# One root for the first group's memory, sums among the dummy matmuls, conv's turn one chunk later, and three statistics of the second group moved forward

### What does this kernel compute?

```python
# x (4, 2048, 512), ctx (4, 77, 512)
mem = layernorm(x)                                # eps 1e-5
comp = conv1d(mem[:, 1024:][:, :77], conv_w, stride 4) + conv_b
x = x + concat([mem[:, :1024][:, comp_len:], comp, mem[:, 1024:][:, 77:], ctx], axis=1)

def quantize(W):
    gamma = mean(abs(W))
    return clip(round(W / (gamma + 1e-5)), -1, 1)

h = relu(layernorm(x) @ quantize(W1).T + b1)      # 512 -> 2048
x = x + h @ quantize(W2).T + b2                   # 2048 -> 512
```

### Which lines change?

It has four parts. The memory statistics of the first group's four tiles get one root and one inverse, where tile 0 had its own ahead of the other three. Three of W1's early sums run on TensorE between the dummies, behind the waits for the additions, and the dummies behind the root are two instead of six. The total of W2's sizes and the turn of conv's rows follow chunk 12 of layer 1 instead of chunk 11 (ScalarE's copy of them follows chunk 13 instead of 12). The statistics of three of the four memory tiles of the second group are taken in VectorE's chunks 12 to 14 of layer 1 instead of behind it, and the root of all four comes two rounded chunks earlier in ScalarE's order.

```diff
--- before.py
+++ after.py
@@ -58,15 +58,17 @@
 OVER_AT = 8
 SIGN_SIZE = 0.5
 WARM_ROWS = 6
-W1_EARLY_SUMS = 3
+WARM_ROOT = 2
 W1_LAST_SUMS = (3, 4, 5, 7, 6, 8)
 W1_LAST_WARM = (2, 2, 6, 4, 2, 1)
 WARM_FIRST = 4
 W1_FIRST_CUTS = ((0, 1), (1, 2), (2, CD))
-CONV_TURN_AT = 11
+CONV_TURN_AT = 12
 W2_ROUND_AFTER = (13, 15)
 B2_SPREAD_AT = 12
 OVER_PARTS = 3
+EARLY_STATS = 3
+EARLY_AT = 12
 OVER_ADDED = 8
 TILE_ORDER = (2, 3, 0, 1)
 WQ_LEAD = 5
@@ -469,8 +471,7 @@
             act.wait_ge(eps_made, 1)
 
             nc.scalar.activation(std[:, 0, CONV:CONV + 1], eps[:, :], ACT.Sqrt)
-            root(0, 0, 1, 1)
-            root(0, 1, T, T)
+            root(0, 0, T, T)
             for j in range(3):
                 abs_sum_w1(j)
             root(1, 0, T, 2 * T)
@@ -496,7 +497,7 @@
                     round_w2(W2_ROUND_AFTER.index(c))
             for c in range(len(W2_ROUND_AFTER), CF):
                 round_w2(c)
-                if c == 5:
+                if c == 3:
                     root(0, T, 2 * T, 3 * T + 1)
                 if c == 13:
                     for t in range(T):
@@ -742,11 +743,10 @@
                                                       ALU.add)
 
             dve.wait_ge(chain_loaded[0], DMA)
-            variance(0, 0, stats(0, 0, memory(0, 0)))
+            first = stats(0, 0, memory(0, 0))
             link(nc.vector.tensor_scalar(b1_over[:, :], b1, -B1_CAP, 0.0, ALU.add, ALU.max))
             capped = link(nc.vector.tensor_scalar(b1_s[:, :], b1, B1_CAP, -B1_CAP, ALU.min, ALU.max))
-            inverse_root(0, 0, 1, 1)
-            add_memory(0, 0).then_inc(x1_made, 1)
+            variance(0, 0, first)
             after(capped)
             nc.vector.tensor_scalar(b1_s[:, :], b1_s[:, :], SCALE, None, ALU.mult).then_inc(b1_capped, 1)
             for t in range(1, T):
@@ -756,19 +756,18 @@
                     variance(0, t - 1, last)
                 last = made
             variance(0, T - 1, last)
-            dve.wait_ge(x1_made, 1)
-            last = stats(1, 0, x1(0, 0))
-            inverse_root(0, 1, T, 2)
-            for t in range(1, T + 2):
+            inverse_root(0, 0, T, 1)
+            for t in range(T + 2):
                 if t < T:
                     add_memory(0, t).then_inc(x1_made, 1)
-                if 1 < t <= T:
+                if 1 <= t <= T:
                     dve.wait_ge(x1_made, t)
                     made = stats(1, t - 1, x1(0, t - 1))
                 if t > 1:
                     variance(1, t - 2, last)
+                if t > 0:
                     last = made
-            inverse_root(1, 0, T, 3, SCALE)
+            inverse_root(1, 0, T, 2, SCALE)
             for t in range(T):
                 normalise(0, t)
             for t in range(T):
@@ -801,7 +800,7 @@
                     dve.wait_ge(windows_loaded, DMA)
                     variance(0, CONV, stats(0, CONV, conv_rows[:, :]))
                 elif c == 6:
-                    inverse_root(0, CONV, CONV + 1, 4)
+                    inverse_root(0, CONV, CONV + 1, 3)
                     nc.vector.tensor_scalar(conv_rows[:, :], conv_rows[:, :], mv[:, 0, CONV, 0:1],
                                             inv[:, 0, CONV:CONV + 1], ALU.subtract, ALU.mult).then_inc(conv_norm, 1)
                 elif c in (4, 5):
@@ -814,7 +813,15 @@
                         w2_parts_added, 1)
                 elif c == 10:
                     invert_w2()
-
+                elif EARLY_AT <= c < EARLY_AT + EARLY_STATS:
+                    t = c - EARLY_AT
+                    dve.wait_ge(xs_loaded[t // TH], DMA)
+                    made = stats(0, T + t, xs[:, 1, t, :])
+                    if t > 0:
+                        variance(0, T + t - 1, last)
+                    last = made
+
+            variance(0, T + EARLY_STATS - 1, last)
             more_w2(len(W2_ROUND_AFTER))
 
             def sum_conv():
@@ -828,17 +835,14 @@
                                             ALU.add).then_inc(conv_summed, 1)
                     so_far = conv_sum[COMP_AT:P, :]
 
+            for t in range(EARLY_STATS, T):
+                dve.wait_ge(xs_loaded[t // TH], DMA)
+                last = stats(0, T + t, xs[:, 1, t, :])
+                more_w2(1)
+                variance(0, T + t, last)
             for j in range(HALVES):
-                dve.wait_ge(xs_loaded[j], DMA)
                 dve.wait_ge(x_loaded[j], DMA)
-            for t in range(T):
-                made = stats(0, T + t, xs[:, 1, t, :])
-                if t > 0:
-                    variance(0, T + t - 1, last)
-                last = made
-                more_w2(1)
-            variance(0, 2 * T - 1, last)
-            rest_scales(5)
+            rest_scales(4)
             for t in range(T - 1):
                 add_memory(1, t).then_inc(x1_made, 1)
                 more_w2(1)
@@ -863,7 +867,7 @@
                     more_w2(1)
             variance(1, 2 * T - 1, last)
             memory_means(1)
-            inverse_root(1, T, 2 * T, 6, SCALE)
+            inverse_root(1, T, 2 * T, 5, SCALE)
             normalise(1, 0)
             normalise(1, 1)
             more_w2(1)
@@ -1056,10 +1060,9 @@
             for t in range(1, T):
                 pe.wait_ge(x1_made, t + 1)
                 warm_up(WARM_ROWS)
-            pe.wait_ge(std_ready, 3)
-            warm_up(WARM_ROWS)
-            for j in range(W1_EARLY_SUMS):
-                w1_threshold(j)
+                w1_threshold(t - 1)
+            pe.wait_ge(std_ready, 2)
+            warm_up(WARM_ROOT)
             for t in range(T):
                 turn(t, ph[t])
             for j, count in zip(W1_LAST_SUMS, W1_LAST_WARM):
```

### What did one profiled run look like?

How to read it: one execution, slowest core, us unless ns; L and a number is a source line. 1 busy time by engine, 2 the same in 40 slices (tenths; PEclk the granted TensorE clock), 3 DMA queues, 4 the chain that set the end, 5 groups by cost and what they waited for, 6 DMA issues and landing times.

```text
span 142.1 us, 2078 instructions; the slowest of 8 cores (139.6 to 142.1 us)
## 1 busy us (share of the span) xinstructions
PE 125.5 (88%) x743; PEld 70.5 (50%) x743; DVE 113.9 (80%) x249; ACT 85.7 (60%) x151; POOL 35.6 (25%) x31
## 2 busy tenths in 40 slices
PE   1000998999999999999999999999999999999992
PEld 1000697544444443344444434444444468888881
DVE  0189879897799974989989999969999899206971
ACT  4007379189999698689246008689999786900000
POOL 5009000499996000000000003000000000099900
PEclk9999999999999999999999999999999999999999
DMA  3998999999999980000001930000000000000464
GB/s 103 235 333 278 339 334 358 339 342 297 344 339 346 316 300 14 0 0 0 0 0 26 192 77 7 0 0 5 0 0 0 0 0 0 5 0 38 183 224 150
DMA packets 9851, 19.62 MB, mean 138 GB/s; under 512 B 4817, under 2 KB 5841, under 8 KB 8946
## 3 DMA queue, kind: packets, MB, share of 16 engines
q1 hardware_dynamic: 9842, 19.50, 43.4%
HBM read 16.35 MB, written 2.10 MB: 130 GB/s over the span
## 4 chain that ended last, share of the span: by engine, by line
PE 74%; ACT 14%; DVE 6%; DMA 4%; issue 0%
PE ph L978 27%; PE ph L991 10%; PE po L991 10%; PE ph L1005 9%; PE po L1005 6%; PE ps L946 5%; DMA consts_chain<-chain_first_rows 4%; ACT w_q L407 4%; ACT h_parts L442 4%; ACT h L446 4%; PE ps L1081 3%; PE ps L1005 2%; DVE bn L539 2%; ACT xt_parts L422 1%; PE po L933 1%; DVE consts_chain L581 1%
## 5 line engine op out<-in xcount | busy, mean ns | idle before, releaser
L978 PE MATMUL ph<-xt_parts,w_q 128*128 128x512 f16 x256 | 56.0, 379 | 0.1
L978 PEld LDWEIGHTS ph<-xt_parts,w_q 128*128 128x128 f16 x256 | 24.8, 98 | 30.2 <-issue 0.5
L369 POOL TENSOR_SCALAR w_q<-w_raw,inv_gamma 128x512 int16<-128x512 f32 x8 | 17.8, 2239 | 12.6 <-DVE inv_gamma L604 12.6
L946 PE MATMUL ps<-ident 128*128 128x256 f16 x45 | 8.7, 350 | 10.9 <-DVE consts_chain L581 10.9
L991 PE MATMUL ph<-w_q,h_parts 128*128 128x512 f16 x64 | 16.4, 379 | 0.0
L991 PE MATMUL po<-w_q,h_parts 128*128 128x512 f16 x64 | 16.4, 379 | 0.0
L442 ACT ACTIVATE h_parts<-ph,b_s 128x512 f16<-128x512 f32 x16 | 11.6, 724 | 5.4 <-PE ph L978 5.4
L655 DVE TENSOR_TENSOR h_parts<-h,h_parts 128x512 f16<-128x512 f32 x16 | 11.1, 698 | 4.4 <-ACT h L446 4.4
L379 POOL TENSOR_TENSOR x_rest<-x_rest,b_all 128x512 f32<-128x512 f32 x4 | 5.0, 1276 | 36.0 <-ACT b_all L520 36.0
L392 ACT ACTIVATE std<-mv,eps 128x4 f32<-128x4 f32 (+2 forms) x6 | 1.8, 304 | 17.3 <-DVE mv L544 17.3
L457 ACT ACTIVATE h_parts<-ph,b_s 128x256 f16<-128x256 f32 (+1 forms) x16 | 9.3, 581 | 4.6 <-PE ph L978 4.6
(11 more groups left out here) (118 smaller groups left out, 211.8 us busy)
## 6 DMA issues: line engine op xcount, KB each, us to landing
w_raw<-w SPq DMA_DIRECT2D x9, 512.0 KB, 12.2
w_raw<-conv_w SPq DMA_DIRECT2D x4, 1024.0 KB, 11.3
w_raw<-w SPq DMA_DIRECT2D x3, 1024.0 KB, 19.5
xs<-memory_rows SPq DMA_DIRECT2D x2, 512.0 KB, 20.3
x_rest<-x_rows SPq DMA_DIRECT2D x2, 512.0 KB, 22.4
out_rows<-consts_chain SPq DMA_DIRECT2D x4, 256.0 KB, 2.1
consts_chain<-chain_rest_rows SPq DMA_DIRECT2D x3, 256.0 KB, 6.9
out_rows<-x_rest SPq DMA_DIRECT2D x3, 256.0 KB, 2.6
```

The lines of the kernel that those rows point to most:

```text
L369: nc.gpsimd.tensor_scalar(w1_whole[:, c, :], w1_raw[:, c, :], inv_gamma[:, 0, 1:2], 1.0, ALU.mult, ALU.min).then_inc(w1_pool_rounded, 1)
L946: nc.tensor.matmul(ps[1][:, 0:2 * P], warm[:, 0:P], warm[:, :], start=True, stop=True)
L978: last = nc.tensor.matmul(z_bank(g, c)[:, :], w1_q[:, c, k * P:(k + 1) * P], part[:, k, :], start=(k == 0 and part is xt_hi), stop=(k == C ...
```

### What were the times without the change?

| | us |
|---|---|
| time, median of 3 runs | 142.77 (142.51 to 144.28) |
| the profiled execution's own time | 143.94 |
| its span, slowest core (all cores 139.6 to 142.1) | 142.1 |
| TensorE matmul busy | 125.5 (88%) |
| VectorE busy | 113.9 (80%) |
| ScalarE busy | 85.7 (60%) |
| GpSimd busy | 35.6 (25%) |
| TensorE busy between 0 and 13.9 us of the span | 0.55 |
| TensorE busy between 58.4 and 86.8 us | 28.40 of 28.40 |

### Faster or slower?

About level: a run takes 0.45% more time than it did.

The changed kernel took 144.16 us (median of 22 runs, 142.88 to 145.16), the kernel before 143.28 us in the same comparison (22 runs, 142.51 to 146.19). The ratio is 1.0045, with a 95% interval of 1.0023 to 1.0067: a small loss, clear of noise, and outside the forecast range. Ratios and counts of cores leave out slow runs (more than 1.5% above the fastest of the same kernel: one of the 22 here, 6 of the 54 of the kernel before); with them in, the two shares in the table's fourth row would be 8% and 26%.

A forecast was written before the change was run, and what follows sets the result against it. TensorE was taken as nearly always busy from the first group's layer 2 on, so only an earlier start or shorter end of layer 1 counts. 142.77 - 1.3 - 0.15 = 141.3 us; predicted 141.4, between 140.4 and 142.6.

The forecast's parts named there:

- The clock: Lead-in: split, cut dummies no longer bring TensorE to its fast rate; layer 1's first chunks lose 2.6 us, for 143.9 us.
- The first turn comes 1.3 us earlier: Lead-in: earlier root and a shorter TensorE queue let the first turn of x start earlier, 0.4 + 0.9 = 1.3 us.
- The 0.9: Lead-in: ScalarE's 0.91 us idle time goes, as TensorE finishes dummies and early sums by about 17.9, before the first normalised tile.
- The 0.4: Lead-in: the single memory root comes at about 10.5, not 11.52, moving layer 1's root from 17.36 to about 16.95.
- Conv's turn a chunk later gives 0.1 to 0.2 us.: Turn of conv: TensorE's 0.61 us wait for W2's sum goes, chunk 12's quantised weights then limit; 0.1 to 0.2 us gained.
- The early statistics bring nothing.: Second group's memory statistics, in VectorE's idle times of layer 1: no gain, since TensorE is already the busy engine behind them.

### Why was the prediction wrong?

**The measured loss.** The main cause is TensorE's rate in the turn of x. With only two dummies behind the root TensorE stands idle for 0.6 to 1.0 us before the first normalised tile. On a core that is at half rate just then (two dummies in 0.59 us instead of 0.38) the 16 transposes take 3.54 to 3.68 us instead of 2.03, and layer 1 starts at 26.1 us; it starts 8.1 to 8.2 us behind the first normalised tile, on the six other cores 6.7. This met two of the eight profiled cores. Over 21 executions 26% of the cores had a span of 141.6 us or more, against 5% before, and as the slowest of eight sets the time, what counts is that 19 of 21 executions had such a core, against 17 of 48. The number of dummies behind the root, changed alone from 0 to 2, 6 and 10, moved this share from 45% to 26%, 9% and 9%, and the ratio to the kernel before from 1.0078 to 1.0045, 1.0005 (0.9971 to 1.0038) and 1.0018 (0.9975 to 1.0060): from six on, no loss clear of noise is measured.

That long cores are cores at half rate was seen in the profiled executions, one of each of the eight kernels, 64 cores in all. All 11 whose transposes took 3.35 us or more had a span of 141.6 us or more. So had six others: five whose first or third tile landed late, two of them in the kernel before, and one whose end came late, 117.2 us behind the start of layer 1 where 116.0 to 116.4 is usual. How the 26% of all executions divide among these kinds is not shown.

**The clock.** The forecast named this as the strongest way to a slower end, with the right mechanism and a time of 143.9 us, but its range ended at 142.6, below that time. It put the cost at 2.6 us in layer 1's first chunks; it struck in the turn, and cost 1.4 to 1.6 us on the cores that it met. The Trainium skill says of it, in "TensorE: Matmul & The Clock Gate", section "What's actually happening", that "the default state is throttled, and activity releases the throttle", and that the watch over it runs freely, so that the moment of the change varies. The traces agree: with the first dummy at 12.67 and 12.68 us on two cores of one execution, one was at full rate at 17.3 us, the other only behind 22.3.

**"The first turn comes 1.3 us earlier" (0.4 from the root, 0.9 from ScalarE's idle time).** This is the step that failed first, and it failed in both terms, because it was read on one core of one execution. That execution had taken 143.94 us, 1.2 us more than the median of 142.77 from which the 1.3 was taken off.

The 0.9: the slowest core of that execution had its dummies at half rate to the end, and TensorE began the turn 1.5 us after the first normalised tile was begun. In no profiled execution does it begin less than 0.59 us after it, and on five of the eight cores it began only 0.6 to 0.85 us after it, so there the shorter queue of TensorE had at most 0.25 us to give.

The 0.4: the single root for the memory does come earlier, but more work then stands between it and the next root. Between the last two roots lie 5.6 to 5.9 us with two roots for the memory (16 profiled cores) and 6.9 to 7.2 us with one (47 of 48 cores), some 1.1 us more. The forecast took the root as 1.0 us earlier and added "about 0.7 us each" for one more addition and one more statistics, which by its own terms makes the next root 0.4 us later, not 0.4 us earlier. That the slowest core after had this root at 16.88, where 16.95 was forecast, is luck: its first tile landed 0.58 us earlier than on the core from which the forecast was read. With the first tile's landing alike there is no gain. Where VectorE's first statistics began between 5.7 and 6.3 us, the first normalised tile came at 17.92 us on average with one root (18 cores) and at 17.96 with two (7 cores). Where it began before 5.2 us, it came at 17.41 with one (25 cores) and at 16.61 with two (8 cores): there the old order ran tile 0's root and addition while the others were still on their way, and the one root has to wait for the last tile. VectorE before, core 5:

```profile
4.35 0.69 DVE L539 BATCH_NORM_STATS2 bn<-consts_chain 128x6 f32<-128x512 f32 x1 [4.35 <-DMA consts_chain<-chain_first_rows]
...
6.41 0.75 DVE L581 SCALAR_TENSOR_TENSOR consts_chain<-consts_chain,inv 128x512 f32<-128x512 f32 x1
...
11.05 1.42 DVE L581 SCALAR_TENSOR_TENSOR consts_chain<-consts_chain,inv 128x512 f32<-128x512 f32 x2
...
16.45 1.92 DVE L587 TENSOR_SCALAR xs<-consts_chain,mv,inv 128x512 f32<-128x512 f32 x4
```

VectorE after, core 0, whose first tile landed at the same time:

```profile
4.36 0.69 DVE L540 BATCH_NORM_STATS2 bn<-consts_chain 128x6 f32<-128x512 f32 x1 [4.36 <-DMA consts_chain<-chain_first_rows]
6.16 0.69 DVE L540 BATCH_NORM_STATS2 bn<-consts_chain 128x6 f32<-128x512 f32 x1 [0.75 <-DMA consts_chain<-chain_rest_rows]
7.36 0.69 DVE L540 BATCH_NORM_STATS2 bn<-consts_chain 128x6 f32<-128x512 f32 x1 [0.51 <-DMA consts_chain<-chain_rest_rows]
...
8.73 0.69 DVE L540 BATCH_NORM_STATS2 bn<-consts_chain 128x6 f32<-128x512 f32 x1 [0.59 <-DMA consts_chain<-chain_rest_rows]
...
11.15 0.75 DVE L582 SCALAR_TENSOR_TENSOR consts_chain<-consts_chain,inv 128x512 f32<-128x512 f32 x1
```

Both add behind the last root at about 11.1, but the changed kernel has tile 0's addition and statistics still ahead of it, and its first normalised tile is made at 17.80 instead of 16.45. How much of the measured time this makes is not settled: with the one root alone the ratio was 1.0033, its interval 0.9992 to 1.0073. It fits that even with six or ten dummies behind the root, where no loss was measured, no gain showed either.

**"Conv's turn a chunk later gives 0.1 to 0.2 us."** Right in sign, too large: 0.07 us, nearly the same on all eight cores. The 0.61 us of waiting from which it was reckoned is that of the weight load, which overlaps the matmuls; TensorE's array stood idle for 0.12 us there, and 0.15 us of waiting for the quantised weights now stands in its place.

**"The early statistics bring nothing."** As forecast, as far as it shows: with the lead-in's edits alone, without conv's turn and the statistics, the ratio was 1.0073 (1.0032 to 1.0114), no better than with them, and from the start of layer 1 to the end of the span it is 116.0 to 116.3 us with both, 116.1 to 116.4 in the kernel before.

### What carries over to other kernels?

A time that is the slowest of eight cores is decided by how often one core has bad luck. Before counting a gain from the slowest core's trace, read the same wait on the other seven; one that stands on one core alone is luck and no work to be saved. Take the gain off the time of the execution in which it was read, not off the median. Dummy matmuls that seem to hold the queue up are also what keeps TensorE busy up to the first real work: shorten what is ahead of them, but let them reach to it.

### What did the runs show of the hardware?

- When the first tile landed differed from core to core and run to run: VectorE's first statistics began between 4.22 and 7.24 us on the profiled cores. On one core VectorE waited 2.44 us for a tile of 256 KB, where on the other profiled cores a tile was waited for 2.12 us at most.
- TensorE fell back from the full rate after short idle times: on one core it stood idle 1.09 and 0.53 us within 2.7 us, with matmuls at full rate between, and the granted clock was then 0.53 and 0.50 (1.2 GHz) from 18.5 to 22.0 us.
- Ahead of the first rise the granted clock in the profile's rows reads 1.00, though six dummies take 1.44 us, against 0.81 later: only the durations show the half rate there, and the 1.00 of every stretch of the kernel before does not mean full rate in its lead-in. The Trainium skill warns, in "TensorE: Matmul & The Clock Gate", section "Seeing it yourself", that the clock's trace events have been seen to be unreliable; that agrees with these rows.
